# A shifted-window transformer block: exp behind the gelus, values behind the projection and the maximum pass

**Profile.** How to read it: one execution, slowest core, us unless ns; L and a number is a source line. 1 busy time by engine, 2 the same in 40 slices (tenths; PEclk the granted TensorE clock), 3 DMA queues, 4 the chain that set the end, 5 groups by cost and what they waited for, 6 DMA issues and landing times.

```text
span 4266.5 us, 201040 instructions
## 1 busy us (share of the span) xinstructions
PE 4151.5 (97%) x88981; PEld 3132.3 (73%) x88981; DVE 3642.4 (85%) x8663; ACT 3024.7 (71%) x4390; POOL 2728.4 (64%) x3367
## 2 busy tenths in 40 slices
PE   8999999999999999999999999999999999999999
PEld 5777777777777777777777777777777777777777
DVE  8888888888888888888888888888888888888886
ACT  5776777677777777777777777777777777777776
POOL 6666666666666666666666666666666666666665
PEclk9999999999999999999999999999999999999999
DMA  1010101010101010101010101010101011101111
GB/s 35 26 30 26 29 26 29 26 29 26 29 26 29 26 29 26 30 26 29 26 29 26 29 26 29 26 29 26 29 26 29 26 29 28 27 26 29 28 28 29
DMA packets 48572, 118.37 MB, mean 28 GB/s; under 512 B 17409, under 2 KB 18529, under 8 KB 47714
## 3 DMA queue, kind: packets, MB, share of 16 engines
q1 hardware_dynamic: 45874, 105.06, 9.0%
q10 hardware_dynamic: 1840, 0.45, 0.1%
HBM read 54.07 MB, written 51.38 MB: 25 GB/s over the span
## 4 chain that ended last, share of the span: by engine, by line
PE 84%; ACT 9%; DVE 4%; issue 3%; POOL 0%; DMA 0%; SPq 0%; DVEq 0%; POOLq 0%
PE GB L908 20%; PE GB L898 10%; PE AT L864 10%; PE GB L809 9%; PE PV L878 6%; PE GB L819 6%; PE GB L889 5%; PE AT L841 4%; ACT L536 4%; PE AT L860 4%; ACT probs L529 3%; DVE probs L611 3%; PE AT L852 3%; PE GB L802 3%; PE GB L792 2%
## 5 line engine op out<-in xcount | busy, mean ns | idle before, releaser
L425 POOL TENSOR_SCALAR xn<-X,moments,rstd 112x128 f32<-112x128 f32 x1813 | 1422.1, 798 | 56.1 <-POOL rstd L418 56.1
L611 DVE TENSOR_TENSOR probs<-AT,bias 113x784 f32<-113x784 f32 x1024 | 947.7, 967 | 472.4 <-PE AT L864 472.2
L529 ACT ACTIVATE probs<-probs 113x784 f32<-113x784 f32 x1024 | 878.3, 858 | 302.7 <-DVE probs L611 290.8
L620 DVE TENSOR_REDUCE mneg<-AT 113x16 bf16<-113x784 f32 x1028 | 945.4, 961 | 67.8 <-PE AT L852 39.7
L418 POOL TENSOR_TENSOR rstd<-vareps,minus_half 112x7 f32<-112x7 f32 x259 | 389.5, 1504 | 829.7 <-DVE vareps L604 829.7
L908 PE MATMUL GB<-w,gT 128*112 128x128 f32 x7280 | 914.3, 277 | 0.4
L898 PE MATMUL GB<-h2T,w 128*128 128x448 f32 (+1 forms) x2080 | 787.1, 512 | 62.2 <-ACT gT L536 58.9
L908 PEld LDWEIGHTS GB<-w,gT 128*112 128x112 f32 x7280 | 822.7, 177 | 24.3 <-issue 0.8
L410 POOL TENSOR_TENSOR divided<-by_query,inv 128x112 f32<-128x112 f32 x1026 | 368.8, 381 | 615.1 <-DVE inv L647 601.6
L518 ACT COPY vb<-GB 49x512 f32<-49x512 f32 x516 | 299.5, 581 | 477.2 <-PE GB L819 471.1
L898 PEld LDWEIGHTS GB<-h2T,w 128*128 128x128 f32 x2080 | 362.8, 189 | 341.6 <-ACT gT L536 177.9
(11 more groups left out here) (68 smaller groups left out, 5045.0 us busy)
## 6 DMA issues: line engine op xcount, KB each, us to landing
X<-in_x SPq DMA_DIRECT2D x262, 112.0 KB
out_dram<-X SPq DMA_DIRECT2D x256, 112.0 KB
X<-in_x SPq DMA_DIRECT2D x262, 84.0 KB
out_dram<-X SPq DMA_DIRECT2D x256, 84.0 KB
w<-in_L_conv_fc_w SPq DMA_DIRECT2D x2, 256.0 KB, 2.9
runs<-in_L_conv_rel_bias_table SPq DMA_DIRECT2D x7, 37.2 KB
wqkv<-in_L_conv_qkv_w ACTq DMA_DIRECT2D x1, 192.0 KB, 2.8
perm<-k_perm ACTq DMA_DIRECT2D x2, 49.0 KB, 3.4
```

The source lines that it names most:

```text
L425: last = pool.tensor_scalar(dst[:, t, :], src[:, t, :], moments[i][:, t, 0:1], rstd[i][:, t:t + 1], ALU.subtract, ALU.mult)
L529: nc.scalar.activation(tile, tile, ACT.Exp).then_inc(probs_ready, 1)
L611: dve.tensor_tensor(probs[g % 2][0:ROWS_USED, strips, cols].rearrange("p r (w c) -> p r w c", c=PAIR), AT[0:ROWS_USED, strips, cols].rearr ...
L620: dve.tensor_reduce(mneg[g % 2][:, 2 * p:2 * p + 2, 0:2 * GW], AT[0:ROWS_USED, 2 * p:2 * p + 2, 0:SLOT].rearrange("p r (a k) -> p r a k", ...
```

**Old kernel.**

| | before |
|---|---|
| median of 3 runs | 4274.15 us (4269.18 to 4275.19) |
| the profiled execution | 4268.59 us, its span 4266.5 us |
| TensorE matmul (PE) busy | 4151.5 us, 97% |
| VectorE (DVE) busy | 3642.4 us, 85% |
| ScalarE (ACT) busy | 3024.7 us, 71% |
| GpSimd (POOL) busy | 2728.4 us, 64% |
| granted TensorE clock | 0.999 of full speed |
| one unit, from its first score matmul to that of the next, in the chain of waits | 2003.49 to 2036.49, so 33.00 us |

**Reference program.**

```python
h = layernorm(x) * norm1_g + norm1_b
hw = windows(roll(h, (-3, -3)))                      # 64 windows an image, 49 tokens each
q, k, v = split(hw @ qkv_w + qkv_b)                  # 16 heads of 8
attn = softmax((q * SCALE) @ k.T + rel_bias + mask)
ow = (attn @ v) @ proj_w + proj_b
x = x + roll(unwindow(ow), (3, 3))
m = gelu((layernorm(x) * norm2_g + norm2_b) @ fc1_w + fc1_b)   # exact gelu, 512 hidden
return x + m @ fc2_w + fc2_b
```

**Patch.** On ScalarE, in the step of group 0, both exps come behind the eight gelus instead of ahead of them. On TensorE, in the step of group 1, the weighted values come behind the projection and the maximum pass. On VectorE, in the step of group 1, residual and maxima come ahead of the wait for the weighted values, shift_rows, turn_heads and invert_sums, and layernorm_stats ahead of turn_back.

```diff
--- before.py
+++ after.py
@@ -521,9 +521,10 @@
                         bank[rows, :].rearrange("p (w h d) -> p w h d", w=8, d=HD))
                 last.then_inc(free, 1)
 
-            def probabilities(g, group):
-
-                for p, (strips, cols, _) in enumerate(pieces(g, 0)):
+            def probabilities(g, group, parts):
+
+                for p in parts:
+                    strips, cols, _ = pieces(g, 0)[p]
                     act.wait_ge(st_drained, 2 * group + (p + 1))
                     tile = probs[g % 2][0:ROWS_USED, strips, cols]
                     nc.scalar.activation(tile, tile, ACT.Exp).then_inc(probs_ready, 1)
@@ -555,10 +556,12 @@
                 for j in range(UNITS):
                     odd = (j + 1) % 2
                     for g in range(GROUPS):
-                        probabilities(g, s * UG + (4 * j + g))
+                        if g:
+                            probabilities(g, s * UG + (4 * j + g), range(2))
                         if g == 0:
                             for c in range(8):
                                 hidden(s, (j, f"H{c}"), c)
+                            probabilities(g, s * UG + (4 * j + g), range(2))
                         if g == 1:
                             parts_out(s, (j, "Qa"), 0, 0, odd)
                             parts_out(s, (j, "Qb"), 0, 1, odd)
@@ -728,22 +731,24 @@
 
                         group = s * UG + (4 * j + g)
                         biased_scores(g, kinds, group)
+                        if g == 1:
+                            residual(s, (j,), past, u4 + (j - 1), s * (UNITS // BUFS * MOVED) + (STORED + MOVED * ((j - 1) // BUFS)))
+                            maxima(3, group + 2)
                         dve.wait_ge(pv_full, group + 1)
                         shift_rows((g + 1) % GROUPS, group + 1)
                         turn_heads(group)
                         invert_sums(group)
-                        if g == 1:
-                            residual(s, (j,), past, u4 + (j - 1), s * (UNITS // BUFS * MOVED) + (STORED + MOVED * ((j - 1) // BUFS)))
-                        maxima((g + 2) % GROUPS, group + 2)
+                        if g != 1:
+                            maxima((g + 2) % GROUPS, group + 2)
                         if g == 2:
                             layernorm_moments(1, u4 + (j + 1))
+                        if g == 1:
+                            layernorm_stats(1, X2[past])
                         turn_back((g - 1) % GROUPS, group, oT[(j if g else j - 1) % 2])
                         if g == 0:
                             dve.wait_ge(x_in[nxt], s * (UNITS // BUFS * MOVED) + MOVED * (1 + (j + 2) // BUFS))
                             layernorm_stats(0, X[nxt])
                             layernorm_moments(0, u4 + (j + 3))
-                        if g == 1:
-                            layernorm_stats(1, X2[past])
                         if g == 2:
                             dve.wait_ge(x2_biased, u4 + (j + 1))
                             mlp_out(s, (j,), 0, older)
@@ -944,7 +949,8 @@
                         scores(g, j % 2)
                         wait_apart(pe, pv_read, group + 1)
                         turn_maxima((g + 1) % GROUPS)
-                        weigh_values(j if g else j - 1, (g - 1) % GROUPS, group)
+                        if g != 1:
+                            weigh_values(j if g else j - 1, (g - 1) % GROUPS, group)
                         if g == 0:
                             wait_past_read(pe, s, j, ("Va", "Vb", "T1a", "T1b", "Ta", "Tb"))
                             fc1(s, (j,), (0, 1))
@@ -963,6 +969,7 @@
                         if g == 0:
                             fc1(s, (j,), range(2, 8))
                         if g == 1:
+                            weigh_values(j, 0, group)
                             project(s, j, "Q", 0)
                             project(s, j, "K", 1)
                         if g == 2:
```

**After the run.** New time over old: 0.9852, so faster.

| | before | after |
|---|---|---|
| median | 4274.67 us | 4212.18 us |
| ratio to before, 95% interval | 1 | 0.9852 [0.9833, 0.9872] |
| the profiled execution | 4268.59 us, span 4266.5 us | 4208.83 us, span 4206.8 us |
| TensorE busy | 4151.5 us, 97% | 4134.3 us, 98% |
| VectorE busy | 3642.4 us, 85% | 3658.0 us, 87% |

The kernel became 1.5% faster. One of the four executions behind the median of after took 12899.34 us, for a reason that nothing here shows; it isn't in the ratio, and the median of the other three is 4208.83 us. A step is timed from its first score matmul to that of the next step; the table has the median over the 128 units. (The unit from which the table of before took its 33.00 us had a group 2 of 8.79 us.) Group 0 gives 0.77 us, group 1 takes 0.25 us back, the others don't move.

What follows compares the result with a forecast made beforehand. The prediction took TensorE, busy for 97% of the span, to bound the kernel. It summed 0.5 us gained less about 0.03 lost, times 128, to 60 us, so 4214 us, with 4196 to 4250 in 8 of 10 cases.

Steps and rivals of the forecast that it cites:

- The two prices in the sum: Per unit on TensorE: 0.5 us gained at fc1 in group 0, about 0.03 us lost by the new orders.
- The table load and the first gelu fall beside fc1's first chunks: Group 0, ScalarE: both at about 2006.1 instead of 2008.7, so the first hidden bank is free before TensorE asks.
- The exp of group 0 would end about 1.8 us too late for the values' old place: ScalarE against TensorE: exp ends near 2015.5, values' old place is 2013.7, so the values pass must move.
- The projection and the maximum pass fill the time until 0.3 us after the exp: TensorE, before the values: projection 1.78 us and maximum pass about 0.95 us, ending near 2015.8.
- The later shift and transpose hide behind Q and K: VectorE: shift delayed to about 2017.9 while TensorE is in Q and K until 2019.8, so nothing new is exposed.
- 0.5 us a unit is gained: Group 0: TensorE's wait at the fourth fc1 chunk goes, about 0.5 us a unit, 58.9 us in all.
- 0 to 0.1 us a unit is lost, 0.03 in the sum: New orders on TensorE and VectorE: little room, 0 to 0.1 us a unit, counted as about 0.03.
- More than some 100 us can't come: Limit on the whole gain: some 100 us, since TensorE idles only 115 us in all.
- the strongest way to slower: Group 0's exp and VectorE's chain over 0.6 us later, TensorE waits before values: about 4290 us; slower 0.07.

**Why the prediction was right, and which of its terms were not.**

The prediction said 4214 us, and 4212.18 us were measured. The main cause is as forecast. In the step of group 0, TensorE's fourth fc1 chunk had to wait until ScalarE had read the first of three rotating banks, and ScalarE read it late, behind two exps (1.74 us) and gelu's table load (1.28 us). Moving the exps behind the gelus ended that: the step went from 9.16 to 8.39 us. The proof is the kernel before with nothing moved but the table loads taken away (exp in gelu's place, which leaves the gelu out): its step went to 8.39 us too, and it took 4179.34 us, ratio 0.9788. The two prices in the sum were wrong, though, and by luck their errors nearly cancelled.

Point by point:

- *The table load and the first gelu fall beside fc1's first chunks, the gelu 2.6 us after the unit's first scores, and the bank is free before TensorE asks for it.* Right, but the gelu came after 3.0 us, since it then had to wait for fc1's first chunk. The first two reads were over at 2015.33, before fc1's third chunk began (2015.39).
- *The exp of group 0 would end about 1.8 us too late for the values' old place (2015.5 against 2013.7), so the values have to move behind the projection and the maximum pass.* Right that they have to. With the exps moved and nothing else, TensorE stood idle for 2.42 us a unit before the values, more than 1.8, as the shorter group 0 brings it there 0.77 us earlier, and the kernel took 4666 us against 4268. I hadn't seen that such a stand also brings the clock down: behind it TensorE ran for a time at a granted 0.50, so that most of the steps of group 1 lost 1.3 to 1.6 us more.
- *The projection and the maximum pass fill the time until 0.3 us after the exp.* Right: the exp ended at 2022.91 and the values began at 2023.37, though 0.28 us of this room is the new loss ahead of the maximum pass, told below.
- *The later shift and transpose hide behind Q and K.* Right, but only with VectorE's new order, which takes residual and maxima ahead of its wait for the values; with the old one the step of group 1 was 9.79 us and the kernel took 4443 us.
- *0.5 us a unit is gained.* Too small: it was 0.77 us. I took the idle time before the fc1 matmul as the cost of the wait. But the profile counts the matmul ahead of the gap as busy to its modelled end, while without a gap the next one starts before that end, and the matmul behind the gap is slower to hand over to its follower: 0.50 us of idle, 0.17 us and 0.10 us. In all, fc1's busy time fell by 32.9 us with the same instructions, beside 55.8 us less idle.
- *0 to 0.1 us a unit is lost, 0.03 in the sum.* Too small: it was 0.25 us, and this is the term that was furthest off. By the prediction's own times the bias addition (1.86 us from about 2013.0) and the projection (1.78 us) end together, near 2014.85, so it counted almost nothing between the projection and the maximum pass. In the trace the addition starts 0.07 us after the last score matmul's end and the maximum pass 0.14 us after the addition's, and the stretch from the projection's start to the maximum pass grew from 1.71 to 1.99 us (0.21 us of it shows as idle, 128 times). The new seams ahead of the projection and behind the values cost 0.14 us more, and Q and K became 0.17 us shorter, now that the residual comes ahead. With the exps left ahead of the gelus, and TensorE and VectorE in the new order, the kernel took 4300.01 us, ratio 1.0074, with a step of 7.99 instead of 7.74 us: the loss belongs to these new orders alone.
- *More than some 100 us can't come, since TensorE idles only 115 us in all.* The change stayed under this, but the reason doesn't hold, as with the 0.5 us: the span fell by 59.7 us and TensorE's idle time only by 42.5, from 115.0 to 72.5. With half of Q's projection moved ahead of the maximum pass the kernel took 4158.72 us, ratio 0.9740 to before, so about 110 us less, while the idle time fell by 64 us, from 115 to 51 (4156.3 − 4105.4). The rest came out of the busy column.

The two wrong terms had opposite signs: 0.77 − 0.25 is 0.52, and I had 0.5 − 0.03 = 0.47. The total was so close because they nearly cancelled; that was luck and not a good sum.

For the strongest way to slower, that exp and VectorE come over 0.6 us late and the values wait, the room was 0.46 us in the end, and it was enough.

**What to carry to other kernels.**

When an engine near its limit shows a short wait, price it by the step's length with the wait against without, or by idle and busy time together: here 0.50 us of idle was 0.77 us of time. When you swap work around a hand-over back and forth between two engines, check what is left between the two handovers; 1.78 us of work against an answer of 1.86 us looked even and cost 0.28 us at that place, and one more piece of 0.75 us put there took 0.37 us away. A reorder that makes one result late pays only if the consumer's other work is moved ahead of its wait as well: the exps moved alone made the kernel 9.3% slower, the new orders on TensorE and VectorE alone 0.7%, and the whole change with VectorE's old order 4.1%.

**What the runs showed of the hardware.**

- The table load started as soon as ScalarE was free, not when its activation's input was there. After the change it ran from 2011.80 to 2013.08 (the activation before it ended at 2011.78), ahead of the first gelu's input, for which ScalarE waited 0.86 us more, until 2013.94. So it was hidden in ScalarE's idle time.
- From the last exp's end (2007.37) to the first gelu (2008.69) a change of table took 1.32 us before the change. The Trainium skill's page "ScalarE: Activation LUTs", section "What ACT_TABLE_LOAD costs", names about 1283 ns for the load and about 1380 ns of drain beside it. The load agrees with the 1.28 us of the rows; a drain of that size isn't in this trace, and the measurement decides.
- A stand of TensorE of 2.42 us in a unit of some 36 us was followed by a granted clock of half for part of the work behind it, in most units and not in all: the steps of group 1 took 10.2, 11.5 to 11.8 or 13.0 us. With two stands of 1.31 and 0.46 us in a unit of 34.0 us (VectorE's old order) the clock was hardly touched, 0.998 on the mean, nor was it with 0.5 us in each unit, as before: 0.999.
